# Context products in halves in the last attention, and the context copy at the head of a slot

## The diff under test

In the last attention the context products of a key tile are issued in two halves of 256 query columns each, one half behind every unit 0 to 7, in place of one whole step behind every odd unit. The first half waits only for the exponentials of its own key tile, and for the copy of the context before. In all three attentions the context copy moves from behind the first unit's exponentials to ahead of them. The causal attentions keep their context steps.

```diff
-    context_at = {1: 0, 2: 1, 4: 2, 5: 3} if causal else {1: 0, 3: 1, 5: 2, 7: 3}
+    context_at = {1: 0, 2: 1, 4: 2, 5: 3} if causal else {x: x for x in range(X)}
...
+            def context_half(G, x):
+                s, half = divmod(x, 2)
+                if half == 0:
+                    pe.wait_ge(probs_ready, 2 * (X * G + U + s + 1))
+                if x == 0:
+                    pe.wait_ge(v_ready, G // GROUPS + 1)
+                    if G >= 1:
+                        pe.wait_ge(o_copied, G)
+                for j in range(GH):
+                    mm = nc.tensor.matmul(o_bank[VW * j:VW * (j + 1), 2 * P * half:2 * P * (half + 1)],
+                                          values[:, G // GROUPS % 2, s, GH * (G % GROUPS) + j, :],
+                                          probs[:, G % 2, j, offset[s] + 2 * P * half:offset[s] + 2 * P * (half + 1)],
+                                          start=x == 0, stop=s == GROUP - 1, skip_group_check=True)
+                if x == X - 1:
+                    mm.then_inc(o_psum, 1)
...
-                        context_step(n - 1, context_at[x])
+                        (context_step if causal else context_half)(n - 1, context_at[x])
...
             def split_turn(n, b, q, turn):
                 done = 0 <= b - 1 < B
-                if turn == 0:
-                    if 0 <= n - 2 < NG:
-                        copy_context(n - 2)
-                elif turn == 1:
+                if turn == 1:
...
                         if early:
                             take_outer(n + 5, 1, o_bank)
-                    if 0 <= n - 2 < NG:
-                        copy_context(n - 2)
...
+                if 0 <= n - 2 < NG:
+                    copy_context(n - 2)
                 for x in range(X):
                     if 0 <= n < NG:
                         exponentials(n, x)
```

## The program it belongs to

```python
x = x + attn(x)        # layer 3, B=4, S=512, NH=16, HD=8
scores = jnp.einsum('bhqd,bhkd->bhqk', q, k) / jnp.sqrt(HD)
probs = jax.nn.softmax(scores, axis=-1)
ctx = jnp.einsum('bhqk,bhkd->bhqd', probs, v)
out = jnp.einsum('bsh,oh->bso', ctx, W_out) + b_out
```

## Baseline

| | |
|---|---|
| time, median of 3 runs | 1650.69 us (1649.7 to 1653.43) |
| profiled execution, its own time | 1644.4 us, span 1642.7 us |
| PE busy | 1207.2 us (73%) |
| DVE busy | 841.6 us (51%) |
| ACT busy | 616.7 us (38%) |
| L1872 context products, all attentions | 166.9 us, 1536 records |
| L2031 exponentials | 320.3 us; idle before them 258.5 us |
| L2150 row maxima | 355.4 us; idle before them 163.3 us |
| L2038 context copies | 48 of 592 ns |

### Profiler output for the unedited kernel

One profiled execution on the slowest core, in us unless ns is written; L12 is line 12 of the kernel. 1 busy time (PEld: TensorE's weight loads), 2 busy tenths in 40 slices (PEclk: granted clock), 3 DMA queues, 4 the chain that ended last, 5 costly groups with the idle time before them and its releaser, 6 DMA issues. The chain is left out here.

```text
span 1642.7 us, 24447 instructions
## 1 busy us (share of the span) xinstructions
PE 1207.2 (73%) x8681; PEld 692.9 (42%) x8689; DVE 841.6 (51%) x2201; ACT 616.7 (38%) x1253; POOL 509.0 (31%) x567
## 2 busy tenths in 40 slices
PE   2664899994877858999995975671773888797294
PEld 2442555552565525556553642430551122222173
DVE  5015656642034557667634567773016889982102
ACT  1221445452322224656552123230333477674041
POOL 5452022112230056667200012136462121202543
PEclk9985999997897978999997988775895599998597
DMA  9432422103521026655507200002323221200334
GB/s 199 114 89 68 101 70 64 43 19 110 137 68 34 1 63 195 183 163 169 156 2 110 43 7 0 1 1 92 97 88 105 68 68 34 79 14 10 89 111 121
DMA packets 146336, 130.83 MB, mean 80 GB/s; under 512 B 19343, under 2 KB 129827, under 8 KB 146224
## 3 DMA queue, kind: packets, MB, share of 16 engines
q1 hardware_dynamic: 128480, 108.81, 24.4%
q10 hardware_dynamic: 11088, 8.70, 2.3%
q0 software_dynamic: 6656, 11.88, 2.2%
HBM read 81.86 MB, written 48.37 MB: 79 GB/s over the span
## 5 line engine op out<-in xcount | busy, mean ns | idle before, releaser
L2150 DVE TENSOR_REDUCE att_maxima<-psum 128x2 f32<-128x1024 f32 (+3 forms) x384 | 355.4, 951 | 163.3 <-PE psum L1814 72.9
L2031 ACT ACTIVATE att_probs<-psum 128x512 f32<-128x512 f32 (+1 forms) x640 | 320.3, 553 | 258.5 <-PE psum L1849 105.9
L102 POOL TENSOR_TENSOR rstd<-var_eps,neg_half 128x4 f32<-128x4 f32 x44 | 45.0, 1022 | 589.0 <-DVE var_eps L93 589.0
L1872 PE MATMUL psum<-att_probs,att_values 128*32 128x512 f32 (+3 forms) x1536 | 166.9, 510 | 2.7 <-ACT att_context_t L2038 2.4
L806 POOL DMA_INDIRECT returned<-moe_out,moe_slot_tokens x112 | 107.8, 963 | 156.0 <-DVE moe_out L767 126.2
L1829 PE MATMUL psum<-att_queries,att_keys 50*128 50x512 bf16 (+3 forms) x512 | 121.3, 353 | 30.8 <-ACT att_probs L2031 24.5
L166 PE MATMUL psum<-ident,normalised_rows 128*128 128x128 f32 x192 | 44.1, 374 | 127.9 <-DVE normalised_rows L111 88.8
L687 ACT ACTIVATE moe_hidden<-psum,moe_b 128x320 f32<-128x320 f32 (+1 forms) x128 | 77.8, 607 | 135.3 <-PE psum L618 134.6
L625 PE MATMUL psum<-moe_w,moe_hidden 128*128 128x128 f32 (+1 forms) x784 | 109.5, 286 | 0.0
L618 PE MATMUL psum<-moe_slot_columns,moe_w 128*128 128x320 f32 (+1 forms) x256 | 106.0, 561 | 2.9 <-ACT moe_slot_columns L682 2.9
L1789 PE MATMUL psum<-att_keys,att_queries 48*128 48x512 bf16 (+3 forms) x512 | 94.5, 377 | 17.0 <-DVE att_maxima L2150 16.9
(11 more groups left out here) (254 smaller groups left out, 2127.3 us busy)
## 6 DMA issues: line engine op xcount, KB each, us to landing
score_terms<-att_parts SPq DMA_DIRECT2D x44, 384.0 KB, 2.9
moe_w<-l_w SPq DMA_DIRECT2D x64, 256.0 KB, 3.0
moe_back<-returned SPq DMA_DIRECT2D x24, 256.0 KB, 4.0
att_queries<-score_terms SPq DMA_DIRECT2D x64, 96.0 KB
att_keys<-score_terms SPq DMA_DIRECT2D x64, 96.0 KB
att_queries<-score_terms SPq DMA_DIRECT2D x16, 384.0 KB, 4.2
att_keys<-score_terms SPq DMA_DIRECT2D x16, 384.0 KB, 5.5
dispatched<-untaken SPq DMA_DIRECT2D x2, 2064.0 KB, 26.7
```

Of the source, the lines that this page charges most:

```text
L1872: mm = nc.tensor.matmul(o_bank[VW * j:VW * (j + 1), first_query[s]:T], values[:, b % 2, s, GH * (G % GROUPS) + j, :], probs[:, G % 2, j, o ...
L2031: nc.scalar.activation(probs[:, G % 2, 2 * p + r, unit_at[u]:unit_at[u] + w], g.psum[:, cols_bank + r, 0:w], ACT.Exp).then_inc(probs_ready, 1)
L2150: ins = nc.vector.tensor_reduce(maxima[:, G % 2, t, 2 * p:2 * p + 2], g.psum[:, rows_bank(k):rows_bank(k) + 2, c0:c0 + w], axis=AX, op=ALU ...
```

## Timing with the edit

The edit hardly moved the run time (-0.45%).

The changed kernel took 1645.01 us (median of 16 runs, 1638.34 to 1652.82) beside 1652.7 us for the kernel before (16 runs, 1649.37 to 1661.85). The ratio is 0.9955 with a 95% interval of 0.9936 to 0.9973: about 7.4 us faster, where 10 had been forecast. Single runs of one kernel scatter by 12 to 15 us, so the two profiled executions can't be compared by their spans (1642.7 and 1643.1 us). They have to be compared stage by stage.

What follows compares the result with a forecast made beforehand. In the last attention, in-order PE limits how fast ACT gets work, with DVE the bound behind PE where there are row products. Gains of 3.6 and 6.5 us, 10 us off 1650.7, gave 1640.5 us, range 1633 to 1649.

Steps and rivals of the forecast that it cites:

- That DVE is the bound behind PE, so that halves give 0.5 us in each of 13 slots, 6.5 us in all: Last attention, slots with row products (12.64 us each): DVE idles only 0.98 us a slot for PE, so 0.5 us gained in each.
- That a half takes 0.55 us: PE in the last attention: estimated from steps of 1.06 us and 0.85 us (384 columns); fits behind a unit's exponentials (1.08 us).
- That the two slots without row products shrink to about 10 us each, 3.6 us in all: Last attention: most of the gap between 11.76 us a slot and ACT's own 9.2 us closes, 1.8 us gained each.
- That the moved copy counts nothing: First two attentions: the copy falls where ACT waits for bias products or has other copies, so nothing was counted.
- The fear that the copy would delay exponentials there: Strongest way to not faster: early copy delays exponentials in the other attentions while DVE starves once per slot; then about 1652 us.

## Looking back

### Why the forecast time held and its reasons did not

A slot is the part of the attention in which one of 16 groups has its exponentials made; it has eight units. A whole context step multiplies the values with one key tile's exponentials over 512 query columns, a half over 256 of them.

**The main cause.** Between the kernel before and the changed one, most of the difference that the profiles show (4.8 to 5.0 of 5.8 us) lies after the last exponential of the last attention, not inside its slots, and is mostly a difference of clock. The remaining context products took 9.9 us before (10.1 in a second profile) and 5.1 us after (5.1 in the second profile). Before, TensorE (PE) fell to its lower clock just ahead of the end of the last exponential and did nearly all of this at 1.2 GHz (mean granted clock 0.58); with the change it stayed at 2.4 GHz (1.00). A mean of 0.58 over 9.9 us means 2 x 0.42 x 9.9 = 8.3 us at the lower level; the same work takes half of that at the upper one, so I estimate that about 4.2 of the 4.8 us are clock. For the rest, PE was further along: the product for the gate logits, ahead of the last context products, started 0.4 us before the end of the last exponential, and 1.2 us behind it in the kernel before.

**What keeps the clock up.** It is the halves in the last two slots, 14 and 15. With halves only from slot 14 on the stretch again took 5.1 us at clock 1.00; with halves only behind the last exponential 8.9 us at 0.62; with the copy moved alone 8.9 us at 0.62. In those two slots PE stood still for 4.0 us before, and for 1.3 us with the halves (busy 19.0 of 23.0 us, then 21.0 of 22.3 us). The Trainium skill, "TensorE: Matmul & The Clock Gate", section "What's actually happening", says of this engine's clock that "the default state is throttled, and activity releases the throttle". At the attention's end these traces agree: more gaps ahead of the same work, lower clock. But 60 us earlier the clock fell in the changed kernel behind 14.0 us with PE busy for 10.9 us, and did not fall with the copy moved alone, where PE was busy for 9.5 of 14.0 us. So that the gaps are the reason is argued, not shown.

**The change has two parts, and the gain needs the moved copy.** With the halves but the copy left in its place the kernel took 1652.2 us (ratio 1.0006, 0.9981 to 1.003), no gain: the stretch after the last exponential took 5.1 us there too, but the attention took 222.0 us, in which PE waited 10.4 us for the copy (and stood at the lower clock several times). With the copy moved and whole steps kept it took 1646.2 us, ratio 0.9974 (0.9946 to 1.0002). In its profile first exponential to end was 347.0 us, as in the changed kernel (347.3 and 346.5 us): 2.7 us came within the attention, 1.0 us after the last exponential and 2.2 us behind the last context copy, this last without a cause that was found. So that the halves add anything to the moved copy is not shown by the times; they trade some 2 us lost within the attention for 3.8 us won behind it.

**That DVE is the bound behind PE, so that halves give 0.5 us in each of 13 slots, 6.5 us in all: wrong.** This is the step that failed. It compared a half (0.55 us) with the room behind one unit's exponentials, and never summed PE over a slot. The instruction behind a half starts 0.57 us after the half does, the one behind a whole step 1.00 us after the step does, so eight halves take 4.56 us of PE where four steps took 4.00, 0.56 us more per slot. PE was the engine with little room: over slots 2 to 13 it is busy 86% of the time with whole steps and 93% with halves. These slots took 157.9 us before, 159.2 us after, and 155.7 us with the copy moved alone: the halves cost 3.4 us there. The half also lands on units that already carry a turn, that is, other work of PE. Ahead of the sixth row product of one such slot (L1789) PE runs two pieces in a row:

```profile
1407.45 1.16 PE L1933 MATMUL psum<-att_wv,normalised_columns 128*128 128x128 f32 x8
1408.54 0.64 PE L1873 MATMUL psum<-att_probs,att_values 128*32 128x256 f32 x8
1409.11 0.39 PE L1789 MATMUL psum<-att_keys,att_queries 48*128 48x512 bf16 x2
```

and VectorE (DVE) waits 0.92 us for the row product. The Trainium skill, "TensorE: Matmul & The Clock Gate", section "The mechanism", has matmuls starting and ending in strict program order. This trace agrees: the row product starts 0.57 us after the half (1408.54 to 1409.11) and overtakes neither piece.

**That a half takes 0.55 us: too low in the measure it was set against.** The forecast took a whole step at 1.06 us and one of 384 columns at 0.85 us, by the length of their records. In that measure a half takes 0.64 us, which is also what a straight line through the two gives (0.21 us for 128 columns). Two halves are 1.28 us, not 1.10 us, so the estimate left out most of what the cut costs. By the start of the next instruction a half takes 0.57 us, but then a whole step takes 1.00 us.

**That the two slots without row products shrink to about 10 us each, 3.6 us in all: far too much.** They took 11.48 and 10.85 us, 0.7 us less in sum than before. In units without other work ACT's wait for PE did fall from 0.72 to 0.29 us; in units with a turn it rose to 0.98 and 0.88 us.

**That the moved copy counts nothing: too low.** With the copy moved alone, first to last exponential of the last attention took 205.3 us against 208.0. Before, the first context step of a slot waited 0.18 us for a copy that stood behind two exponentials; without that wait a plain slot takes 12.42 us in place of 12.67, which makes 1.3 of the 2.7 us; 0.8 us more are one slot that had a short window at the lower clock before and none with the copy alone. The slots of the first attention at full clock did not move (13.59 us before and after), those of the second neither (14.17 us). The fear that the copy would delay exponentials there was unfounded: the second attention took 218.4 us with it and 218.8 us without. PE waited for the copy only 0.7 us in the whole last attention of the changed kernel, so the copy did not starve DVE either.

**The stretch after the last exponential: not in the sum at all.** It gave 4.8 to 5.0 us. So the forecast of 10 us off was met by a measured 7.4 us through luck, for other reasons: about 0.6 us within the attention (the copy's 2.7 us less what the halves cost, 2.1 us in sum), about 5 us after it. From the first exponential on, the two pairs of profiles show 352.9 and 352.5 us before, 347.3 and 346.5 us after, 5.8 us less in the mean, which lies inside the measured interval (0.27% to 0.64%, 4.5 to 10.6 us). The remaining 1.6 us of the measured 7.4 us aren't shown by any stage.

### What to carry to other kernels

Before cutting work on an in-order engine into finer pieces, add up that engine's whole time in one period, pieces and their fixed parts, and see which places already carry other work: finer pieces pay where the engine has gaps, and cost where it is full. Here cutting only the last two slots and the products behind them, and moving the copy everywhere, left slots 3 to 13 as short as with the copy alone and kept the 5.1 us at the end; its time of 1641.7 us (ratio 0.993 to 0.9987) can't be told from that of the whole change. Look also at the granted clock of what follows a stretch with gaps: here the work behind it ran at the lower level. And try each part of a change by itself, as one of them may carry the gain.

### What the runs showed of the hardware

- The granted clock fell at the attention's end in all four profiles in which PE had gaps of 0.69 us through the two slots ahead (busy 19.0 of 23.0 us in the kernel before, 18.6 of 22.5 us with the copy alone), and stayed at 1.00 in all four in which halves filled most of them (21.0 of 22.3 us with the change). The stretch behind took 8.9 to 10.1 us in the first four and 5.1 us in the others.
- PE's busy time just ahead did not decide it everywhere: 60 us earlier the clock fell behind 14.0 us with PE busy for 10.9 us (the changed kernel), and stayed at 1.00 behind 14.0 us with PE busy for 9.5 us (the copy alone).
- Elsewhere windows at the lower clock come and go between executions of the same kernel and cost 1.6 us (one slot of the second attention, 17.37 against 15.82 us); between two kernels whose slots were otherwise equal it was 7.0 us (two slots of the last attention). Slots without such a window repeat to 0.1 us.
